# Self-attention of a perceiver block: block-diagonal queries and gathered heads by DMAs of 16-partition blocks in place of GpSimd's masked products

**Profile.** One profiled execution on the slowest core, in us unless ns is written; L12 is line 12 of the kernel. 1 busy time (PEld: TensorE's weight loads), 2 busy tenths in 40 slices (PEclk: granted clock), 3 DMA queues, 4 the chain that ended last, 5 costly groups with the idle time before them and its releaser, 6 DMA issues. The chain is left out here.

```text
span 1010.3 us, 19833 instructions
## 1 busy us (share of the span) xinstructions
PE 880.7 (87%) x5257; PEld 628.5 (62%) x5257; DVE 766.1 (76%) x3162; ACT 599.9 (59%) x1951; POOL 172.8 (17%) x300
## 2 busy tenths in 40 slices
PE   3897979999998899998998556187999999999998
PEld 2565657676766677676775445166666766676754
DVE  5339999999989999899999920044788677767765
ACT  2353879899988899998999684032232223322220
POOL 1000000000001000010000000025344433443331
PEclk9999889999999899999999577568999989998999
DMA  5211101111111011110101000020000000000000
GB/s 213 98 54 48 48 2 54 51 46 18 49 55 47 7 53 53 51 47 11 53 6 45 6 6 7 7 85 1 6 7 6 10 5 5 6 10 5 5 6 16
DMA packets 46833, 33.06 MB, mean 33 GB/s; under 512 B 40396, under 2 KB 42710, under 8 KB 44566
## 3 DMA queue, kind: packets, MB, share of 16 engines
q1 hardware_dynamic: 45300, 30.93, 10.2%
q10 hardware_dynamic: 1442, 1.19, 0.4%
HBM read 25.41 MB, written 4.46 MB: 30 GB/s over the span
## 5 line engine op out<-in xcount | busy, mean ns | idle before, releaser
L790 DVE SCALAR_TENSOR_TENSOR junk_v<-s_sb,tau 128x257 bf16<-128x257 f32 x512 | 215.2, 492 | 1.1
L1328 PE MATMUL e_ps<-w_exp,xt 128*128 128x512 f32 x256 | 137.3, 664 | 0.0
L512 PE MATMUL k_ps<-ctx_sb,wk 128*128 128x257 f32 x512 | 129.5, 395 | 3.0 <-PEq L104 3.0
L664 ACT ACTIVATE junk_a<-s_sb,neg 128x257 bf16<-128x257 f32 x256 | 127.5, 521 | 3.2 <-DVE neg L836 3.2
L672 ACT ACTIVATE s_sb<-s_sb,neg 128x257 f32<-128x257 f32 x256 | 127.2, 514 | 0.1
L522 PE MATMUL v_ps<-wv,ctx_sb 128*128 128x256 f32 x512 | 127.1, 393 | 0.0
L757 DVE MAX8 top<-s_sb 128x8 f32<-128x257 f32 x256 | 98.6, 415 | 36.7 <-ACT s_sb L652 31.6
L535 PE MATMUL s_ps<-k_t,q_bd 64*128 64x258 f32 x512 | 91.9, 436 | 27.8 <-ACT s_sb L652 26.8
L512 PEld LDWEIGHTS k_ps<-ctx_sb,wk 128*128 128x128 f32 x512 | 92.6, 191 | 35.2 <-issue 24.5
L790 DVE SCALAR_TENSOR_TENSOR junk_v<-s_sb,low 128x257 bf16<-128x257 f32 x256 | 105.5, 485 | 0.6
L522 PEld LDWEIGHTS v_ps<-wv,ctx_sb 128*128 128x128 f32 x512 | 96.3, 198 | 15.3 <-issue 4.0
(11 more groups left out here) (188 smaller groups left out, 1470.3 us busy)
## 6 DMA issues: line engine op xcount, KB each, us to landing
ctx_sb<-in_ctx_t SPq DMA_DIRECT2D x16, 1028.0 KB, 4.8
x_sb<-in_x SPq DMA_DIRECT2D x4, 512.0 KB, 6.3
queries<-q_t SPq DMA_DIRECT2D x4, 512.0 KB, 2.6
q_bd<-queries SPq DMA_DIRECT2D x128, 16.0 KB, 1.8
al_wide<-al_t SPq DMA_DIRECT2D x128, 1.0 KB
o_t<-o_sb SPq DMA_DIRECT2D x128, 16.0 KB
w_exp<-in_w_exp SPq DMA_DIRECT2D x1, 2048.0 KB, 9.6
out_x<-acc SPq DMA_DIRECT2D x16, 128.0 KB, 1.7
```

Source lines behind the costliest of these rows:

```text
L512: mm = nc.tensor.matmul(k_ps[:, m, 0:LK], wk[:, c, m * P:(m + 1) * P], ctx_sb[:, g.c % 2, b, c, :], start=(c == 0), stop=(c == NC - 1))
L664: nc.scalar.activation(junk_a[:, r % JUNK, :], s_sb[:, g.c % 4, r // T, r % T, 0:LK], ACT.Relu, bias=neg4[:, g.c % 2, r:r + 1], accum_out= ...
L790: newton.post(v.scalar_tensor_tensor(junk_v[:, r % JUNK, :], row, t[:, 0, r:r + 1], row, ALU.is_gt, ALU.mult, accum_out=total[:, 0, r:r + 1]))
L1328: mm = nc.tensor.matmul(e_ps[:, p % 2, :], xt2[:, g.c % 2, c, :], w_exp[:, c, p * 512:(p + 1) * 512], start=(c == 0), stop=(c == NC - 1))
```

**Old kernel.**

| What | Value |
|---|---|
| Time, median of 3 runs (lowest, highest) | 1011.91 us (1009.37, 1012.11) |
| The profiled execution: its own time / its span | 1012.14 us / 1010.3 us |
| Busy over the whole span: TensorE, VectorE, ScalarE, GpSimd | 87%, 76%, 59%, 17% |
| Busy in 760 to 800 us: TensorE, VectorE, ScalarE, GpSimd | 39.92, 30.71, 12.18, 16.52 us of 40 |
| Granted clock of TensorE in 760 to 800 us | 0.91 |
| One full step (scores of one tile to scores of the next) | 784.63 to 805.20 us |
| GpSimd, one operation: query product L1180, x32 | 1.04 us |
| GpSimd, one operation: head product L1198, pair sum L1201, sum L1206, each x32 | 1.04, 0.73, 0.46 us |

**Computes.**

```python
x = x + _L0_xattn_ref(_layernorm(x), ctx_1024, ctx_1024, ...)
x = x + _L0_attn_ref(_layernorm(x), L0_attn_W_attn, ...)
x = x + _L0_ffn_ref(_layernorm(x), L0_ffn_router_w, ...)

def _L0_attn_ref(x, W_attn, b_attn, W_proj, b_proj):
    qkv = jnp.einsum('btc,oc->bto', x, W_attn) + b_attn
    q, k, v = jnp.split(qkv, 3, axis=2)        # each to (B, 16 heads, T, 16)
    att = jnp.einsum('bhqd,bhkd->bhqk', q, k) * scale
    att = jnp.where(causal, att, -jnp.inf)
    att = jax.nn.softmax(att, axis=-1)
    out = jnp.einsum('bhqk,bhkd->bhqd', att, v)
    out = out.transpose(0, 2, 1, 3).reshape(Bsz, Tlen, C)
    return jnp.einsum('btc,oc->bto', out, W_proj) + b_proj
```

**Modification.** Two groups of eight DMAs for each tile take the place of GpSimd's products. `spread_queries` copies each head's 16 partitions of `q_t` to its column block of `q_bd`, which is filled with zeros once at the start. `gather_output` copies each head's 16 partitions of the right column block of `o_sb` to `o_t`. Both are issued by SyncE, which also stores the outputs. GpSimd keeps the two roots and the residual input. Semaphores of the DMAs (16 counts each, 8 DMAs, one semaphore for each of two buffers) replace those of GpSimd.

```diff
+        bd_in, o_in, bd_zeroed = [sem("s_bdin0"), sem("s_bdin1")], [sem("s_oin0"), sem("s_oin1")], sem("s_bdzeroed")
             def _(sp):
                 sp.dma_start(w_exp[:, :, :], a["w_exp"]).then_inc(e_in, 16)
...
+                def store(g):
+                    sp.wait_ge(e_taken, g.n * 4 + 4)
+                    row = out[:, bass.ds(g.n, 1), :].rearrange("p o d -> p (o d)")
+                    sp.dma_start(row, acc[:, g.c % 2, :]).then_inc(stored[g.c % 2], 16)
+
+                def spread_queries(g):
+
+                    sp.wait_ge(qk_kept, g.n + 1)
+                    for at in range(0, P, DH):
+                        j = at // DH % T
+                        sp.dma_start(q_bd[at:at + DH, g.c % 2, :, :, j * LQ:(j + 1) * LQ].rearrange("p c b q -> p (c b) q"),
+                                     q_t[at:at + DH, g.c % 2].rearrange("p c (b q) -> p (c b) q", b=G)).then_inc(bd_in[g.c % 2], 16)
+
+                def gather_output(g):
+
+                    sp.wait_ge(o_copied, g.n * 2 + 2)
+                    for at in range(0, P, DH):
+                        j = at // DH % T
+                        sp.dma_start(o_t[at:at + DH, g.c % 2].rearrange("p c (b q) -> p (c b) q", b=G),
+                                     o_sb[at:at + DH, :, :, j * LQ:(j + 1) * LQ].rearrange("p c b q -> p (c b) q")
+                                     ).then_inc(o_in[g.c % 2], 16)
+
+                def step(k, prepares, projects, attends, leads, ends):
+                    if leads:
+                        gather_output(k.plus(-1))
+                    if projects:
+                        spread_queries(k.plus(1))
+                    if ends:
+                        store(k.plus(-2))
+                sp.wait_ge(bd_zeroed, 1)
+                steps(sp, step)
...
+                nc.gpsimd.memset(q_bd[:, :, :, :, :], 0.0).then_inc(bd_zeroed, 1)
...
-                def block_diagonal(g):
-                    pool.wait_ge(qk_kept, g.n + 1)
-                    if g.from_two():
-                        pool.wait_ge(s_made, g.n - 1)
-                    for c in range(NC):
-                        qv = q_t[:, g.c % 2, c, :].rearrange("p (b q) -> p b q", b=G).unsqueeze(2).to_broadcast([P, G, T, LQ])
-                        ins = nc.gpsimd.tensor_tensor(q_bd[:, g.c % 2, c].rearrange("p b (j q) -> p b j q", j=T), qv,
-                                                      head_mask(G), ALU.mult)
-                    ins.then_inc(bd_made, 1)
...
-                def gather_output(g, c):
...
                 def scores(g):
-                    pe.wait_ge(bd_made, g.n + 1)
+                    pe.wait_ge(bd_in[g.c % 2], (g.half + 1) * (16 * P // DH))
...
                 def project_out(g):
-                    pe.wait_ge(o_kept, g.n * 2 + 2)
+                    pe.wait_ge(o_in[g.c % 2], (g.half + 1) * (16 * P // DH))
...
                 def keep_output(g, c):
                     act.wait_ge(o_made, g.n * 2 + (c + 1))
-                    if g.c:
-                        act.wait_ge(o_masked, g.n * 2 + (c - 1))
+                    if c == 0 and g.c:
+                        act.wait_ge(o_in[(g.c - 1) % 2], Tile(g.i, g.c - 1, 2).half * (16 * P // DH) + (16 * P // DH))
```

More of the change, by code:

```diff
@@ L1097, in attention_and_experts @@
         o_sb = sb("s_o", [P, NC, G, T * LQ])
-        om = sb("s_om", [P, NC * G, T, LQ])
-        o_pair = sb("s_opair", [P, NC * G, 2, LQ])
         o_t = sb("s_ot", [P, 2, NC, P])
@@ L1120, in attention_and_experts @@
         normed1, turned1, kept1 = sem("normed1"), sem("turned1"), sem("kept1")
-        qk_made, qk_kept, v_made, v_kept, bd_made = (sem(f"s_{n}") for n in ("qk_made", "qk_kept", "v_made", "v_kept", "bd_made"))
+        qk_made, qk_kept, v_made, v_kept = (sem(f"s_{n}") for n in ("qk_made", "qk_kept", "v_made", "v_kept"))
+        bd_in, o_in, bd_zeroed = [sem("s_bdin0"), sem("s_bdin1")], [sem("s_oin0"), sem("s_oin1")], sem("s_bdzeroed")
         s_made, masked, softmax, exp_made, probs_made = (sem(f"s_{n}") for n in ("s_made", "masked", "softmax", "exp_made", "probs_made"))
         p_turned, p_kept, o_made, o_copied = (sem(f"s_{n}") for n in ("p_turned", "p_kept", "o_made", "o_copied"))
-        o_masked, o_paired, o_kept = (sem(f"s_{n}") for n in ("o_masked", "o_paired", "o_kept"))
         xr_made, y_made, x2_made = sem("xr_made"), sem("s_y_made"), sem("x2_made")
@@ L1141, in steps @@
                 peeled(c)
-        def head_mask(n):
-            return quad_mask[:, :].unsqueeze(1).unsqueeze(3).to_broadcast([P, n, T, LQ])
         with nc.Block() as block:
@@ L1216, in step @@
                         root_of(k.plus(-1))
[L1217 to L1221, removed]
                 steps(pool, step)
@@ L1377, in keep_projections @@
                     if g.from_two():
-                        act.wait_ge(bd_made, g.n - 1)
                         act.wait_ge(s_made, g.n - 1)
```

**Effect.** Slower: a run takes 2.7% more time than it did.

The changed kernel takes 1037.6 us (median of 4 runs, 1034.97 to 1042.65) against 1010.66 us for the kernel before (4 runs, 1009.37 to 1012.11): ratio 1.0272, 95% interval 1.0229 to 1.0315. It is slower by 27 us. The profiled execution of the changed kernel took 1034.97 us, the lowest of its four, with a span of 1033.1 us against 1010.3 us, so the traces show 22.8 of the 27 us.

What follows compares the result with a forecast made beforehand. The prediction took TensorE to set the pace in the changed stage, with 20.6 us full steps. It summed 1012 + 4 (full steps) + 12 (fill and drain) - 3 (VectorE) = 1025, and took 1024 us, range 1010 to 1035.

Steps and rivals of the forecast that it cites:

- GpSimd's work is off the path in full steps: Full steps of 20.6 us: GpSimd's results are ready before TensorE asks, so only the DMAs' new latency counts.
- The DMAs take 5.1 us to issue: Each group of eight DMAs on SyncE: 5.14 us to issue serially, about 1.8 us to land, gathering about 6.9 us.
- the queries land in time in full steps: Spread queries in full steps: kept near 796.6, they land near 803.6, 1.6 us before their use.
- the earlier of the two readings: Gathered heads in full steps: landing near 790.8 if counted from the last issue's start, otherwise near 791.4.
- A late gather makes each full step 0.1 to 0.7 us longer: Some 13 full steps: heads land after the present projection start, adding about 4 us together, even if the clock stays up.
- Start and end lose 12 us: Pipeline fill and drain: uncovered latency of first spread queries, first gather (some 3 us) and last gather (4.4 us), about 12 us.
- VectorE's relief: Early steps bounded by VectorE: its small operations, slowed beside GpSimd, speed up and give back perhaps 3 us.
- The other side: Whole kernel 1005 us: just-in-time landings, full clock saving 1 us in 13 steps, hidden fill, VectorE's gain; chance of faster 0.10.

**Why the prediction was right in direction and wrong in size.**

The forecast was 1024 us with a range of 1010 to 1035; the measured time is 1037.6 us, 27 us over the kernel before where about 12 had been forecast. The main cause is that each group of eight small DMAs is issued one after the other by SyncE, 0.6 us each, and the last lands 2.0 us after its issue began: the gathered heads come 6.3 us or more after a tile's scores start, and TensorE is ready for them after 6.05 us at its usual clock (0.72 on the mean of that stretch) and after 4.6 us at the full one. With four of the eight gathering DMAs issued by ScalarE instead, and nothing else changed, the kernel took 1020.6 us instead of 1037.6. With the gather alone by DMAs it took 1027.7 us, with the queries alone 1018.0, and the kernel before 1011.9 beside them. The 8.7 us that two issuers leave lie mostly at the start, where nothing covers the spread queries' latency: 7.8 us there in the trace, 1.9 in the full steps and 3.5 at the end, less a cross-attention 2.8 us shorter.

- *GpSimd's work is off the path in full steps, so its removal brings nothing there.* Right. With GpSimd's operations left out and no DMAs in their place, the twelve full steps (from the fourth tile's scores to the last tile's) took 246.4 us against 243.9 us before, though VectorE was busy 25 us less in them.
- *The DMAs take 5.1 us to issue and the queries land in time in full steps.* Right. A group took 5.11 us in the step read, and with only the queries spread by DMAs TensorE was idle for 0.34 us of the twelve steps, the queries being there 2.2 us before their use. The landing counts from the start of the last issue (1.9 to 2.6 us, median 2.0, for the gather), the earlier of the two readings that had been left open.
- *A late gather makes each full step 0.1 to 0.7 us longer, 4 us together, since the landing sets the step whatever the clock does.* This is the step that failed. Seven ordinary steps did grow by 0.4 us each, but the twelve grew by 11.7 us. The forecast saw the head of a step (scores to output projection) as the longer of landing and work, and left out what stands behind it. The slow stretch of TensorE's clock, before in the head of each of the last ten steps, moved about: in one step the head ran at full clock and waited 2.35 us for the landing, and then the clock fell and the rest took 16.2 instead of 14.5 us; in another the clock stayed low past the landing, and the step took 22.2 us. TensorE's idle time in the twelve steps went from 1.3 to 7.7 us and its busy time from 242.5 to 247.9, with mean clocks of 0.93 and 0.92. Of the 11.7 us, 9.8 went away when two engines issued the gather, and with them the idle time (0.1 us left) and the moving of the slow stretch; about 2 us are two early steps that had been shorter before, at a full clock, and lost this with GpSimd's operations left out and no DMAs too.
- *Start and end lose 12 us and VectorE's relief gives 3 back.* Direction right, size too small: 13.8 us net. The end was put at 4.4 us and took 6.5 more than before: TensorE idled 4.33 us for the last gather, and after that its clock was 0.51, so that the next expert matmuls took 3.43 us instead of 1.88. The start was put at some 5 us net and took 7.3 more. The forecast had one wait for spread queries, 4.9 us more than before; TensorE waited for them at the first three scores, 6.9, 2.2 and 1.5 us, where it had waited 1.6 us once before. For the first gathered heads it waited 1.9 us instead of 0.5, where 3 more had been forecast. The start has one piece that the forecast did not have: the zero fill of the query blocks by GpSimd held VectorE's first copies for 1.9 to 2.0 us each instead of 0.23 us, and the stage's first matmul started 1.7 us later after the load of the expert weights; without this fill, with the queries made by GpSimd, the copies were at 0.36 us for both and the start was 2.4 us shorter than before. And leaving GpSimd's operations out gave back more than forecast: the start was 7.7 us shorter with neither them nor the DMAs. That holds both VectorE's gain and the end of the waits for GpSimd's own results. The DMAs then added 15.0 us to it.
- *The other side, 1005 us with waits that keep the clock up.* Did not happen. In three of the twelve steps the head did run at full clock beside a wait of 1.7 to 2.4 us, but what the clock saved before a landing was spent waiting for it.

On the fixed cost of a DMA the Trainium skill, "DMA: Bandwidth & Descriptors", section "Anatomy of one DMA — SWDGE (gpsimd) path", names about 2.0 us, most of it until the data is confirmed, for DMAs of GpSimd's path. The trace's medians of 1.9 and 2.0 us for 16 KB issued by SyncE, from the start of the issue, come to the same figure on another path. The same page, "Rules for kernel authors", says that spreading DMAs over several issuing engines saves only the sequencer's issue time. The run with two issuers agrees, with this kernel's twist that issue time was the scarce thing: with four issues on each of two engines instead of eight on one it took 17 us less. On the held copy the Trainium skill, "SBUF — State Buffer", section "Who interferes with whom", says that a VectorE copy in a 2-port mode and a GpSimd instruction lock each other out for a whole instruction. The copy of 0.23 us that took 1.98 us beside a fill of 1.79 us agrees; in which mode it ran no run here shows. The copies and the fill, before and after, and then the end of the pipeline (the wait for the last gather, and what TensorE did after it):

```profile
656.85 0.36 DVE L1437 COPY b_vb<-ctx_sb 128x128 f32<-128x128 f32 x2 [5.77 <-PEq L912]
...
654.16 2.08 DVE L1425 COPY b_vb<-ctx_sb 128x128 f32<-128x128 f32 x2 [5.27 <-PEq L912]
...
654.30 1.79 POOL L1184 MEMSET s_bd<- 128x2048 f32 x1
...
1006.09:1010.40 4.31, 0.00 (x0) 0.00 (x0) 0.97 (x2) 0.00 (x0) 0.00 (x0) 0.79 0.19 23
1010.40:1015.50 5.10, 5.09 (x8) 2.62 (x9) 1.19 (x4) 0.00 (x0) 0.55 (x1) 0.51 0.00 0
```

What stays open: why the slow stretch of the clock moves from step to step when the heads come late. The runs show that it does, where it fell and what it cost, and that it kept its place in all twelve steps once two engines issued the gather. A late gather is not its only occasion: with the queries alone by DMAs one of the twelve steps took 22.2 us too, with no wait for gathered heads. The parts of the start were not run one by one either.

**What to carry to other kernels.**

Cost a group of small DMAs as the number of issues times the issue time (here 0.6 us) plus one landing (2 us), and hold it against the time until the consumer asks, at the consumer's full clock and not at the mean one. Work on an engine that is mostly idle is not worth removing for a longer latency: 8.7 us were to be had here with nothing in its place (about 11, by estimate, without the fill that this kernel kept), and they lay in the start and not in the full steps. Where such a group is wanted all the same, split its issue over two engines' queues (17 us less here, and still 8.7 us over the kernel before), and look at the start and the end of the pipeline first, since nothing covers the latency there.

**What the runs showed of the hardware.**

- An engine that is off the path paid for GpSimd: in the middle steps VectorE's busy time fell from 181.9 to 156.9 us for the same 484 instructions once GpSimd's products were gone. With the gather's products and sums left in it was 155.7 us, with the query products left in 172.2 us, so the query products slowed it by themselves and the gather's operations did not; both together slowed it most. It gained no time, as TensorE set the pace.
- TensorE's granted clock after a wait: with 4.33 us idle before the last projection it was 0.51 over the next 5.1 us, while the kernel before, with 0.43 us idle at the same place, had 1.00 over the next 2.8 us. After a wait of 2.35 us in a middle step it was 0.89 over 16.18 us. But waits of 1.73 and 1.82 us in two others were followed by 14.5 us at 1.00.
- A 16 KB DMA of 128-byte rows took 0.60 us to issue (median of 128 gathers), and much the same on ScalarE's queue (median 0.62 of 64, beside 0.61 on SyncE's in that run). What ScalarE's own operations lost by it did not reach TensorE in the twelve steps, where it was idle for 0.1 us.
